# A gated cross-attention layer with routed experts: the routing work moved half a step later inside the attention loop

## The diff under test

The gate product of batches 0 to 5 is written to the query bank TQ instead of the projection bank AT. On TensorE it goes behind the first half of the values; the turn of the next queries follows the spread directly and the projection follows that; the rank product goes behind the second half of the values. On VectorE the slots of a batch move into the next step, behind the inversion; the choice moves behind the residual; the first statistics move up. On GpSimd the sends of a batch move into the next step and come first, before both normalisation roots and the choice's exponential. On ScalarE the copy of the queries comes before the second tanh. At the start, the first normalisation, key split and low queries come before the key bias. In the last step the turn of the first slots moves behind the spread and the turn of the normalised rows.

```diff
--- before.py
+++ after.py
@@ -173,7 +173,7 @@
             return AV if b == LATE else AT
 
         def gate_bank(b):
-            return rank_bank(b)[:, 0:ST * E].rearrange("p (s e) -> p s e", s=ST)
+            return (TQ if b < LATE else rank_bank(b))[:, 0:ST * E].rearrange("p (s e) -> p s e", s=ST)
         HB = [bank[:, i, :] for i in range(HP)]
         XT = bank[:, 4, :]
         YB = [bank[:, 6 + s, :] for s in range(SS)]
@@ -390,14 +390,14 @@
                             choice(b + 1)
 
             def step(b):
+                if 0 <= b - 3:
+                    send(b - 3)
+                if b + 3 < B:
+                    rstd(b + 3, mv1, ve1, mv1_done, ve1_done, rstd1, rstd1_done)
+                if 0 <= b - 1:
+                    rstd(b - 1, mv2, ve2, mv2_done, ve2_done, rstd2, rstd2_done)
                 if 0 <= b - 2:
                     choice(b - 2)
-                if 0 <= b - 1 < B:
-                    rstd(b - 1, mv2, ve2, mv2_done, ve2_done, rstd2, rstd2_done)
-                if 0 <= b - 2:
-                    send(b - 2, b + 3 if b + 3 < B else None)
-                elif b + 3 < B:
-                    rstd(b + 3, mv1, ve1, mv1_done, ve1_done, rstd1, rstd1_done)
 
             rstd(0, mv1, ve1, mv1_done, ve1_done, rstd1, rstd1_done)
             rstd(1, mv1, ve1, mv1_done, ve1_done, rstd1, rstd1_done)
@@ -443,6 +443,7 @@
             pool.wait_ge(second_out, 16 * (E - 1))
             for b in range(3, B):
                 step(b)
+            send(B - 3)
             rstd(B - 1, mv2, ve2, mv2_done, ve2_done, rstd2, rstd2_done)
             choice(B - 2)
             send(B - 2, choose_next=True)
@@ -545,13 +546,11 @@
                     keep_values(b - 1)
                 if 0 <= b - 2 < B:
                     xn2_turned(b - 2)
-                if b < B:
-                    weigh(b, 0)
-                    bounded(b, 1)
+                weigh(b, 0)
                 if b + 1 < B:
                     queries(b + 1)
-                if b < B:
-                    weigh(b, 1)
+                bounded(b, 1)
+                weigh(b, 1)
                 if 3 <= b < B - 1:
                     first_high(b - 3)
                 if b == B - 1:
@@ -795,6 +794,12 @@
 
             dve.wait_ge(x_in[0], 32)
             stats1(0)
+            norm1(0)
+            split_keys(0)
+            for c in range(DC):
+                dve.wait_ge((first_high_query, q_high)[c], 1)
+                dve.tensor_tensor(q_t[0][:, 1, c, :], (TQ, AT)[c][:, c * S:(c + 1) * S], q_t[0][:, 0, c, :],
+                                  ALU.subtract).then_inc((first_low_query, q_low)[c], 1)
             dve.wait_ge(c_done, 1)
             dve.tensor_scalar(shift[:, :], scal2[:, 1:2], -1.0, EXP_ROOM, ALU.mult, ALU.add
                               ).then_inc(shift_done, 1)
@@ -804,12 +809,6 @@
             dve.wait_ge(mask_in, 16)
             dve.tensor_scalar(key_bias[:, :], mask_u8[:, :], MASKED, shift[0:NK, :], ALU.mult, ALU.add
                               ).then_inc(shift_done, 1)
-            norm1(0)
-            split_keys(0)
-            for c in range(DC):
-                dve.wait_ge((first_high_query, q_high)[c], 1)
-                dve.tensor_tensor(q_t[0][:, 1, c, :], (TQ, AT)[c][:, c * S:(c + 1) * S], q_t[0][:, 0, c, :],
-                                  ALU.subtract).then_inc((first_low_query, q_low)[c], 1)
             dve.wait_ge(x_in[1], 16)
             stats1(1)
             norm1(1)
@@ -819,38 +818,41 @@
             stats1(2)
 
             def step(b):
-                if 0 <= b - 1 < B:
+                if 0 <= b - 1:
                     invert(b - 1)
+                if 0 <= b - 3:
+                    slots(b - 3)
                 if b + 1 < B:
                     split_keys(b + 1)
                 first_low(b, 0)
-                if 0 <= b - 1 < B:
+                if 0 <= b - 1:
                     attend(b - 1)
-                if 0 <= b - 2:
-                    choose(b - 2)
                 if b + 2 < B:
                     norm1(b + 2)
-                first_low(b, 1)
+                if b + 3 < B:
+                    if b + 3 == 4:
+                        dve.wait_ge(x_in[3], 16)
+                    stats1(b + 3)
                 if b + 1 < B:
                     low_query(b + 1)
                 if b == B - 1:
                     dve.wait_ge(bias_in, 32)
                     for e in range(EARLY):
                         b_in_of(e, e)
-                if 0 <= b - 1 < B:
+                if 0 <= b - 1:
                     residual(b - 1)
+                first_low(b, 1)
                 if 0 <= b - 2:
-                    slots(b - 2)
+                    choose(b - 2)
                 if b == B - 1:
                     invert(b)
-                if 0 <= b - 1 < B:
+                if 0 <= b - 1:
                     norm2(b - 1)
-                if b + 3 < B:
-                    stats1(b + 3)
+                if b == B - 1:
+                    slots(b - 2)
 
             step(0)
             dve.wait_ge(scal_done, 2)
-            dve.wait_ge(x_in[3], 16)
             step(1)
             dve.wait_ge(consts_done, 1)
             for b in range(2, B):
@@ -1095,10 +1097,8 @@
 
             def project(b):
                 pe.wait_ge(att_done, b + 1)
-                if b == B - 1:
-                    pe.wait_ge(rank_read, LATE)
-                elif b >= 1:
-                    pe.wait_ge(topi_done, b)
+                if b >= 2:
+                    pe.wait_ge(rank_read, b - 1)
                 for s in range(ST):
                     for c in range(DC):
                         ins = pe.matmul(AT[:, s * D:(s + 1) * D], att_t[:, c, s * P:(s + 1) * P], wo_sb[:, c, :],
@@ -1110,16 +1110,17 @@
                 pe.wait_ge(q_low, min(b + 3, B))
                 if b >= 1:
                     pe.wait_ge(xn2_t_done, b)
+                    pe.wait_ge(topi_done, min(b, LATE))
                 turn(TQ, pay[b % PAYS]).then_inc(t2_done, 1)
 
             def gate(b):
                 pe.wait_ge(xn2_t_done, b + 1)
-                if b == LATE:
+                if b < LATE:
+                    pe.wait_ge(q_low, min(b + 4, B))
+                elif b == LATE:
                     pe.wait_ge(av_kept, B)
                 else:
                     pe.wait_ge(x2_done, b + 1)
-                    if 1 <= b < LATE:
-                        pe.wait_ge(rank_read, b)
                 gt = gate_bank(b)
                 for s in range(ST):
                     for c in range(DC):
@@ -1143,22 +1144,18 @@
                     scores(b, 1)
                 if 0 <= b - 2:
                     turn_xn2(b - 2)
-                if 0 <= b - 1 < B:
+                if 0 <= b - 1:
                     spread(b - 1)
+                turn_queries(b + 1)
+                if 0 <= b - 1:
+                    project(b - 1)
+                values(b, 0)
                 if 0 <= b - 2:
                     gate(b - 2)
-                if b + 1 < B:
-                    turn_queries(b + 1)
-                if 0 <= b - 1 < B:
-                    project(b - 1)
-                if b < B:
-                    values(b, 0)
-                if b + 1 < B:
-                    scores(b + 1, 0)
+                scores(b + 1, 0)
+                values(b, 1)
                 if 0 <= b - 2:
                     rank(b - 2)
-                if b < B:
-                    values(b, 1)
 
             def keep_busy(n):
 
@@ -1223,15 +1220,15 @@
             scores(last, 1)
             turn_xn2(last - 2)
             spread(last - 1)
-            gate(last - 2)
             project(last - 1)
             values(last, 0)
+            gate(last - 2)
+            values(last, 1)
             rank(last - 2)
-            values(last, 1)
+            spread(last)
+            turn_xn2(last - 1)
             pe.wait_ge(tanh_done, B * DC)
             turn_slots(0)
-            spread(last)
-            turn_xn2(last - 1)
             project(last)
             gate(last - 1)
             pe.wait_ge(w_split, 1)
```

## The program it belongs to

```python
def attention(query, key, value, mask, W_out, scale, log_C):      # 16 heads of 16
    u = einsum('hbqd,hbkd->hbqk', q, k) * scale / sqrt(16)
    logits = where(mask, -inf, tanh(u) * exp(log_C))
    return merge_heads(softmax(logits) @ v) @ W_out.T

def ffn(x, W_gate, W_in, b_in, W_out, b_out):                     # 8 experts, top 2
    top_w, top_idx = top_k(x @ W_gate, 2)
    combine = sum over k of one_hot(top_idx) * softmax(top_w)
    return sum over e of combine[..., e] * (gelu(x @ W_in[e] + b_in[e]) @ W_out[e] + b_out[e])

x = x + tanh(g_xattn) * attention(layernorm(x), ctx, ctx, mask, ...)   # x: 8 x 256 x 256, ctx: 8 x 120 x 256
x = x + tanh(g_ffn) * ffn(layernorm(x), ...)                           # W_in[e]: 256 x 1024, W_out[e]: 1024 x 256
```

## Baseline

| what | before |
|---|---|
| time, median of 3 | 342.26 us (340.69 to 343.07) |
| profiled execution | 341.68 us, span 340.0 us |
| TensorE (PE) busy | 320.6 us, 94% |
| VectorE (DVE) busy | 258.5 us, 76% |
| ScalarE (ACT) busy | 199.1 us, 59% |
| GpSimd (POOL) busy | 130.9 us, 39% |
| ScalarE waiting for turned rows (L538 for L1017), to 110 us | 7.1 us in 7 waits |
| ScalarE waiting for scores (L510 for L1054), to 110 us | 3.0 us in 3 waits |
| TensorE's projection (L1104) waiting for the choice (L698), to 140 us | 2.7 us in 6 waits |

### One profiled run, no edit

How to read it: one execution, slowest core, us unless ns; L and a number is a source line. 1 busy time by engine, 2 the same in 40 slices (tenths; PEclk the granted TensorE clock), 3 DMA queues, 4 the chain that set the end, 5 groups by cost and what they waited for, 6 DMA issues and landing times.

```text
span 340.0 us, 9555 instructions
## 1 busy us (share of the span) xinstructions
PE 320.6 (94%) x3364; PEld 299.7 (88%) x3364; DVE 258.5 (76%) x709; ACT 199.1 (59%) x374; POOL 130.9 (39%) x181
## 2 busy tenths in 40 slices
PE   8699999999899999999999999999999999999990
PEld 8467777777679999999999999999999999999990
DVE  2766789998788976499798599787898878895550
ACT  1797988898895375357337525733763474366340
POOL 2432287666666873303303311331233033113312
PEclk9899999999999999999999999999999999999997
DMA  6999935257238455483473662952259144124302
GB/s 170 295 270 288 301 117 188 82 136 256 80 103 272 157 155 82 114 233 62 117 234 54 181 190 31 243 146 46 34 145 242 16 64 83 42 31 63 51 13 31
DMA packets 35325, 46.03 MB, mean 135 GB/s; under 512 B 3167, under 2 KB 31071, under 8 KB 35167
## 3 DMA queue, kind: packets, MB, share of 16 engines
q1 hardware_dynamic: 24328, 30.43, 30.9%
q0 software_dynamic: 7088, 9.51, 15.7%
q10 hardware_dynamic: 3879, 5.68, 5.6%
HBM read 29.49 MB, written 16.13 MB: 134 GB/s over the span
## 4 chain that ended last, share of the span: by engine, by line
PE 73%; ACT 16%; DVE 3%; issue 3%; DMA 2%; ACTq 0%; POOL 0%; DVEq 0%
PE bank L1188 31%; PE bank L1202 21%; PE bank L1209 11%; ACT probs L510 7%; ACT probs L520 7%; PE bank L1017 4%; PE bank L1054 2%; DMA mask_u<-mask_cols 2%; PE bank L1104 1%; PE bank L1072 1%; ACT q_t L495 1%; PE bank L1081 1%; DVE bn L622 1%; PE bank L1092 1%; PE bank L1126 1%
## 5 line engine op out<-in xcount | busy, mean ns | idle before, releaser
L594 ACT ACTIVATE hid_parts<-bank,b_in_now 128x256 fp32r<-128x256 f32 x152 | 66.4, 509 | 108.7 <-PE bank L1188 108.7
L461 POOL DMA_INDIRECT out<-y_sb,dest_i x38 | 60.6, 1594 | 151.3 <-DVE y_sb L929 145.2
L1188 PE MATMUL bank<-xs_t,w_in_sb 128*128 128x256 f32 x912 | 112.0, 281 | 0.0
L1188 PEld LDWEIGHTS bank<-xs_t,w_in_sb 128*128 128x128 f32 x912 | 109.4, 188 | 0.0
L1202 PE MATMUL bank<-w_out_sb,hid_parts 128*128 128x256 f32 x608 | 79.7, 283 | 0.0
L1202 PEld LDWEIGHTS bank<-w_out_sb,hid_parts 128*128 128x128 f32 x608 | 74.6, 189 | 0.0
L594 ACT ACTIVATE hid<-bank,b_in_now 128x256 f32<-128x256 f32 x152 | 67.1, 522 | 0.0
L909 DVE TENSOR_TENSOR hid_parts<-hid,hid_parts 128x512 fp32r<-128x512 f32 x76 | 50.4, 687 | 12.3 <-ACT hid L594 12.3
L1209 PE MATMUL bank<-w_out_sb,hid_parts 128*128 128x256 f32 x304 | 42.7, 282 | 0.0
L1209 PEld LDWEIGHTS bank<-w_out_sb,hid_parts 128*128 128x128 f32 x304 | 38.9, 189 | 0.4 <-DVE hid_parts L909 0.2
L383 POOL DMA_INDIRECT slot_rows<-pay,slot_i x32 | 34.7, 1086 | 10.1 <-issue 6.6
(11 more groups left out here) (131 smaller groups left out, 369.1 us busy)
## 6 DMA issues: line engine op xcount, KB each, us to landing
w_in_raw<-w_in SPq DMA_DIRECT2D x6, 1024.0 KB, 6.2
w_out_raw<-w_out SPq DMA_DIRECT2D x6, 1024.0 KB, 9.7
xs<-slot_rows SPq DMA_DIRECT2D x20, 260.0 KB, 2.8
slot_rows<-pad SPq DMA_DIRECT2D x17, 260.0 KB, 4.7
w_in_raw<-w_in ACTq DMA_DIRECT2D x2, 1024.0 KB, 8.7
out<-x_all SPq DMA_DIRECT2D x8, 256.0 KB
w_out_raw<-w_out ACTq DMA_DIRECT2D x2, 1024.0 KB, 8.5
keys_raw<-keys_dram SPq DMA_DIRECT2D x8, 240.0 KB, 10.1
```

The costliest lines, as they stand in the source:

```text
L461: pool.indirect_dma_start(out=out, out_offset=bass.IndirectOffsetOnAxis(ap=dest_i[:, s:s + 1], axis=0), in_=y_sb[:, s, :], in_offset=None, ...
L594: ins = act.activation(out[:, 2 * m + k, :], HB[m][:, k * SLOT:(k + 1) * SLOT], ACT.Gelu, bias=b_in_now[i][:, 2 * m + k:2 * m + k + 1])
L1188: ins = pe.matmul(HB[m // 2][:, (m % 2) * SLOT:(m % 2 + 1) * SLOT], w_in_sb[i][:, w_part, c, m * P:(m + 1) * P], xs_t[:, x_part, c, :], st ...
```

## Forecast, written ahead of the run

The prediction took ScalarE to set the pace in the attention steps. Gains of 0.3 (start), 0.4 (step 2) and 0.4 us (end), less 0.4 us added, gave -0.7 us: 341.6 us, between 339.4 and 343.4.

## Measured

Slower: a run takes 0.68% more time than it did.

The changed kernel takes 344.61 us in the median of 7 runs (343.99 to 346.52), the kernel before 342.23 us beside it. The ratio is 1.0068, with a 95% interval from 1.0048 to 1.0089: slower by about 2.4 us. The profiled execution took 344.09 us, with a span of 342.2 us against 340.0.

The account below looks back on a forecast made before the run.

Parts of the forecast that it names:

- the case that was given most weight: Whole kernel: time stays within 1% of the kernel before, chance 0.84; faster by over 1% 0.10, slower by over 1% 0.06.
- Only swaps two ScalarE jobs: Attention steps 3 to 6: queries' copy ahead of the second tanh is neutral, so steps stay near 11.36 us.
- The 0.4 us of the end: At the end: first slots' turn (0.66 us) no longer stands between last values and spread, a gain of 0.4 us.
- All that the change adds: Slots delaying the attention product, GpSimd's sends ahead of the second normalisation's root, later last-step sends: charged 0.4 us together.
- The strongest way to slower: Sends hold the root, normalised rows reach TensorE late, about 1 us in each of four steps: 346 us; no separate chance.
- Start and step 2: Gains of 0.3 us from TensorE's 0.81 us low-query wait, and 0.4 us from ScalarE's 0.81 us score wait in step 2.
- A delay that was feared: VectorE: a dozen small slot jobs between inversion and key split delay the attention product about a us, hidden except in step 4.
- the wait for turned rows: Steps 3 to 6: ScalarE's one idle wait, 1.15 us for an older batch's turned second-normalised rows, is left alone.
- TensorE's wait at the projection was slack: Attention steps: removing TensorE's 0.38 us wait for the choice's reading of the shared bank gains nothing, except in step 2.

## Afterwards

### Why the prediction was wrong

The prediction was 341.6 us in a range from 339.4 to 343.4, 0.7 us faster than the kernel before. Measured were 344.61 us, 2.4 us slower and outside the range; the change stayed within 1%, the case that was given most weight, but on the other side. The main cause is twofold, in about equal parts. ScalarE's new order costs 1.1 us: alone in the kernel before it raised the time from 342.35 to 343.48 us, about half of it by an overlap that is lost in every step. The routing (the choice of experts and the sending of rows to their slots) and the slot rows, moved later in the last step, cost 1.3 us: from the last exponential's end to the first product of the second slot tile the changed kernel takes 22.4 us, the kernel before 21.1, and so do the two kernels that changed only ScalarE's order (21.1) or only the start (21.0). Part of this second loss came back by experiment: with the sixth batch's routing put back in the last step and the last attention product ahead of the slots' copy, the excess over the kernel before was 1.2 us, not 2.4 (the 95% intervals of the two ratios still overlap a little, 1.0048 to 1.0089 and 1.0009 to 1.0060).

- **"Only swaps two ScalarE jobs" was wrong.** The prediction held that the steps stay at 11.36 us when the copy of the queries goes ahead of the second tanh. Before, this copy stood between the second tanh and the exponential that reads it. Independent neighbours on ScalarE overlap by 0.1 us in the records; an exponential right behind its own tanh starts only when the tanh is done, 2.00 us after the tanh's start, where the copy started after 1.85 us (70.05 to 71.90 in the kernel before). The copy was free filling. Every step from 3 to 6 became about 0.15 us longer, 0.58 us in all, because ScalarE sets the pace there, as the prediction itself said. All seven kernels profiled with the new order have steps of 11.50 to 11.55 us; the kernel before and the one with only the start changed have 11.36 to 11.38. The Trainium skill (Perfetto Trace Analysis, "Summary: the profiler window per engine type") says that a record of ScalarE runs from the arithmetic to the acknowledged write; by that, the next job may start inside the tail of a record unless it has to wait for that write. The trace agrees: 0.11 us of overlap without a dependence, a gap of 0.03 us with one.
- **The 0.4 us of the end came out with the wrong sign, as +1.3 us.** The prediction counted as a gain that the turn (transposition) of the first slots' rows no longer stands between the last values and the spread of the inverted sums on TensorE. It overlooked what follows this turn: on VectorE the copy of the turned slots comes ahead of the last attention product, so a later turn holds the projection (1.38 us, 0.41 before). And the turn could not have stayed where it was: the load of its rows goes out 3.4 us later (98.56 us, 95.14 before), since the sends moved half a step; put back ahead of the spread, the turn had TensorE wait 1.72 us for the load.
- **GpSimd's queue at the end was under-charged.** All that the change adds was put at 0.4 us. The sixth batch's sends start 4.7 us after the last exponential's end, 2.0 us before the change, and the last root, the exponentials and two more batches' sends stand behind them. The strongest way to slower was named rightly as a mechanism, the root behind the sends, but placed in four steps; there ScalarE's wait for the turned rows stayed at 1.16 us. It bit only at the end, and only once the attention product came first: the root then stood 1.65 us behind its statistics, and TensorE waited 1.29 us for the normalised rows. Neither chain alone is the cause: with the attention product first alone the kernel took 344.9 us (1.0086 of the kernel before beside it), with the routing early alone 344.73 us (1.0061), with both 344.0 us (1.0034), where the changed kernel has 1.0068; and 10 of the 12 runs with both are below the fastest of the ten with the routing early alone. Even with both, the second slot tile starts 21.9 us after the last exponential, and TensorE waits 0.87 us for the seventh batch's choice of experts.
- **Start and step 2 gained nothing that can be measured.** They were put at 0.3 and 0.4 us. The first normalisation starts at 5.65 us, 8.22 before, but the turn behind it on TensorE follows the warm-up products and starts at 8.42 us, and at 8.38 us in a kernel whose start was not changed; the wait of 0.81 us for the first low query stayed. The first tanh came 0.64 us sooner, at 10.85 us, but in that kernel without the changed start it came at 10.87. The start alone in the kernel before gave a ratio of 0.9992 (0.9970 to 1.0015). ScalarE's wait for scores at the end of step 2 did fall, from 0.81 to 0.53 us, but step 2 became 0.78 us longer, not 0.4 shorter: TensorE stood still for 0.97 us in the middle of a group of sums, 0.05 us before.
- **A delay that was feared did not come.** The slots, eight small VectorE jobs and not a dozen, were to delay the attention product by about a us. In step 5 it starts 4.56 us after the step's first tanh, 5.01 before, as the inversion ahead of it now starts after 0.64 us in place of 2.61.
- **Right were** the wait for turned rows (1.15 us before, 1.16 after) and that TensorE's wait at the projection was slack: it only changed its releaser, 0.38 us for the choice, 0.34 us for the attention product.

What stays open: why TensorE's stand in step 2 is longer. It was 0.05 us in the kernel before and 0.59 us with only the start changed; these two issued the first pad writes, which preset the slot memory, 7.2 us ahead of it. It was 0.97 to 1.52 us in the eight other kernels profiled, where they went out 8.9 us ahead or more; what links the two was not tried. The kernel with ScalarE's order alone has it too (0.97 us). In its trace 0.63 us are lost in steps 3 to 6, by the lost overlap, and 0.62 us in step 2; so about half of its 1.1 us is the overlap, by this one trace, and the cause of the rest is not shown. Open is also how the 1.3 us of the end divide between the late turn and the late routing.

### What to carry to other kernels

On an engine that sets the pace, look at which neighbours depend on each other: an independent copy between a tanh and the exponential that reads it was free here, and moving it elsewhere cost 0.15 us in every step. Moving work "half a step later" in a software pipeline left the wait in the steps as it was (1.16 us) and cost 1.3 us at the end; follow it into the last step, where the queue of the helper engine starts late and what follows inherits it. When two chains of equal length hold the end, taking away one shows no gain; test them together before calling either harmless.

### What the runs showed of the hardware that was not expected

In step 2 TensorE stands still in the middle of a group of 32 products, in nine of the ten kernels profiled for 0.59 to 1.52 us (0.05 us in the kernel before), always behind the 18th and with nothing to wait for in the profile. The DMA engines are nearly full there: from 20 to 42 us their mean share is 1.00 in the kernel before and 0.94 in the changed one. The Trainium skill (Runtime: NRT & Kernel Launch, "Instruction fetch mechanics") says that each engine's sequencer fetches the next block of instructions by its own DMA queue while it executes the present one, and calls the cost of crossing a block mostly hidden. A late fetch would fit the fixed place, and the traces have a packet that fits it too: one of 16 KB, of the kind "instruction" on queue q8, lands at 29.02 us in the kernel before and at 29.61 us in the changed one, and in all ten kernels TensorE's weight loads go on 1.4 to 1.8 us after it has landed, however long the stand. No run changed this fetch alone, so that it is the cause is not shown.

In two experiments, ScalarE's old order in the changed kernel and the routing early alone, the granted clock of TensorE was 0.65 and 0.66 from 105 to 110 us, part of that stretch at the lower of its two levels, 1.2 instead of 2.4 GHz. TensorE had waited 0.54 and 0.39 us for the slot rows and then 1.38 us for the attention product; the changed kernel, which waited the same 1.38 us but not for the rows, kept its clock at 1.00. At the low clock the eight products of a projection took 2.84 and 3.21 us instead of 1.99. With the gate's and the first expert products, that added about 3.2 and 1.7 us to these two executions (an estimate from their rows against those of the changed kernel), on top of the waits themselves.
